# An image's weight scaling moved from GpSimd to VectorE, and a load wait moved behind the odd remainder

### What is the reference?

```python
xn = group_norm(x, groups=32, eps=1e-5)          # 16 channels a group, over all pixels
f  = relu(einsum('nchw,oc->nohw', xn, W_conv) + b_conv)      # 512 -> 128 channels
g  = relu(xn.mean((2, 3)) @ W_conv.T + b_conv)
kern1 = ((g[:, :, None] * wk  + bk ) * wck  + bck )          # 5 x 5, depthwise, per image
kern2 = ((g[:, :, None] * wk2 + bk2) * wck2 + bck2)          # 3 x 3, dilation 2
y1 = fuse(dw_conv(f, kern1)); y2 = fuse(dw_conv(f, kern2))   # 128 -> 256 channels each, + b_fuse
return x + concatenate([y1, y2], axis=1)
```

### Which lines change?

The Newton step and the product with the transposed weights run on VectorE, behind the reciprocal, which is taken twice (into SBUF and into PSUM). std, the second reciprocal, newton and rvec lie in a PSUM bank instead of SBUF. GpSimd splits all four tiles of its chunk in a row and then makes wn_lo. VectorE takes the statistics of tiles 1 and 2 in step j = 4 only behind the first add_y. In every step VectorE's wait for the load of the chunk that it takes statistics of stands behind the odd remainder, ahead of those statistics, where it stood ahead of the odd remainder.

```diff
@@ -43,7 +43,8 @@
 Y_START = 2
 BN = 6
 VAR_AT = 2 * CT
-NORM_STEPS = 1
+STEPS_AT = 3 * CT
+NORM_STEPS = 6
 NORM_FROM = 4
 EVEN, ODD = range(2)
 SEAM = HALO * W
@@ -131,11 +132,8 @@
         dev = sb("dev", [P, CT])
         dev2 = sb("dev2", [P, CT])
         var = sb("var", [P, CT])
-        std = sb("std", [P, CT])
         rstd = sb("rstd", [P, CT])
-        newton = sb("newton", [P, CT])
         pace = sb("pace", [P, CT])
-        rvec = sb("rvec", [P, CT])
         bconv_scaled = sb("bconv_scaled", [P, 1])
         shift_pair = sb("shift_pair", [P, CT, 2])
         wn = sb("wn", [P, CT, CM])
@@ -157,6 +155,9 @@
         even_bank = banks("even_bank")
         f_bank = banks("f_bank")
         small_bank = banks("small_bank")
+
+
+        std, rstd2, newton, rvec = [small_bank[:, a:a + CT] for a in range(STEPS_AT, STEPS_AT + 4 * CT, CT)]
 
         def band_view(b):
             return b[:, 0:2 * BAND].rearrange("p (k r w) -> p k r w", k=2, w=W)
@@ -191,8 +192,6 @@
         dev_ready = sem("dev_ready")
         dev2_ready = sem("dev2_ready")
         pair_step = sem("pair_step")
-        root_step = sem("root_step")
-        rstd_ready = sem("rstd_ready")
         wn_step = sem("wn_step")
 
         paced = sem("paced")
@@ -218,6 +217,7 @@
         t_done = sem("t_done")
         windows_read = sem("windows_read")
         sp_paced = sem("sp_paced")
+        dve_paced = sem("dve_paced")
         odd_done = sem("odd_done")
         even_done = sem("even_done")
         oh_ready = sem("oh_ready")
@@ -394,21 +394,6 @@
                 pool.tensor_tensor(pair_lo, shift_pair[:, :, :], pair_hi.bitcast(F32),
                                    ALU.subtract).then_inc(pair_ready, 1)
 
-            def refine_root(n):
-
-                pool.wait_ge(rstd_ready, n + 1)
-                pool.tensor_tensor(newton[:, :], rstd[:, :], rstd[:, :], ALU.mult).then_inc(root_step, 1)
-                pool.wait_ge(root_step, 4 * n + 1)
-                pool.tensor_tensor(newton[:, :], newton[:, :], var[:, :], ALU.mult).then_inc(root_step, 1)
-                pool.wait_ge(root_step, 4 * n + 2)
-                pool.sem_inc(paced, 1)
-                pool.tensor_scalar(newton[:, :], newton[:, :], -0.5, 1.5, ALU.mult, ALU.add).then_inc(root_step, 1)
-                pool.wait_ge(root_step, 4 * n + 3)
-                pool.tensor_tensor(rvec[:, :], newton[:, :], rstd[:, :], ALU.mult).then_inc(root_step, 1)
-                pool.wait_ge(root_step, 4 * n + 4)
-                factors = rvec[:, :].rearrange("p (t a) -> p t a", a=1).broadcast_to([P, CT, CM])
-                pool.tensor_tensor(wn[:, :, :], wconv_t[:, :, :], factors, ALU.mult).then_inc(wn_step, 1)
-
             def rest_of_weights(n):
                 pool.wait_ge(wnh_ready, n + 1)
                 pool.tensor_tensor(wn_lo[:, :, :], wn[:, :, :], wn_hi[:, :, :].bitcast(F32),
@@ -422,11 +407,8 @@
                         pass
                     elif j == NORM_FROM:
                         split_shift(n + 1)
-                        split_x(g, k, at, (0,))
-                        refine_root(n + 1)
-                        split_x(g, k, at, (1,))
+                        split_x(g, k, at)
                         rest_of_weights(n + 1)
-                        split_x(g, k, at, (2, 3))
                     else:
                         split_x(g, k, at)
                     if not final or j + CONV_LEAD < GROUPS:
@@ -466,8 +448,6 @@
 
             split_x(1, 1, CHUNK)
             split_shift(0)
-            pool.wait_ge(wconv_ready, 1)
-            refine_root(0)
             rest_of_weights(0)
             rest_of_f(0)
             split_x(2, 2, 2 * CHUNK)
@@ -480,7 +460,7 @@
         def _(act):
             def root(n):
                 act.wait_ge(var_ready, n + 1)
-                nc.scalar.activation(std[:, :], var[:, :], ACT.Sqrt).then_inc(std_ready, 1)
+                nc.scalar.activation(std, var[:, :], ACT.Sqrt).then_inc(std_ready, 1)
 
             def square_deviations(n):
                 act.wait_ge(dev_ready, n + 1)
@@ -690,9 +670,17 @@
                 nc.vector.scalar_tensor_tensor(var[:, :], small_bank[:, VAR_AT:VAR_AT + CT], EPS, grp[:, :, 1],
                                                ALU.add, ALU.add).then_inc(var_ready, 1)
 
-            def norm_reciprocal(n):
+            def norm_weights(n):
+
                 dve.wait_ge(std_ready, n + 1)
-                nc.vector.reciprocal(rstd[:, :], std[:, :]).then_inc(rstd_ready, 1)
+                nc.vector.reciprocal(rstd[:, :], std)
+                small(nc.vector.reciprocal(rstd2, std), n, 2)
+                small(nc.vector.tensor_tensor(newton, rstd[:, :], rstd2, ALU.mult), n, 3)
+                small(nc.vector.tensor_tensor(newton, var[:, :], newton, ALU.mult), n, 4)
+                small(nc.vector.tensor_scalar(newton, newton, -0.5, 1.5, ALU.mult, ALU.add), n, 5)
+                small(nc.vector.tensor_tensor(rvec, rstd[:, :], newton, ALU.mult), n, 6)
+                factors = rvec.rearrange("p (t a) -> p t a", a=1).broadcast_to([P, CT, CM])
+                nc.vector.tensor_tensor(wn[:, :, :], wconv_t[:, :, :], factors, ALU.mult).then_inc(wn_step, 1)
 
             for j in range(1, GROUPS):
                 dve.wait_ge(first_loaded[j], 16)
@@ -701,7 +689,7 @@
             norm_channels(0)
             norm_deviations(0)
             norm_variance(0)
-            norm_reciprocal(0)
+            norm_weights(0)
 
             dve.wait_ge(lines_ready, 1)
             dve.wait_ge(bands_zeroed, 1)
@@ -741,21 +729,21 @@
                 if norms and j == NORM_FROM:
                     norm_deviations(n + 1)
                 rest_of_band(even_bank, EVEN, even_split(g))
-                if stats_on:
-
-                    dve.wait_ge(x_loaded, loaded(image_ahead, k))
                 rest_of_band(odd_bank, ODD, odd_split(g))
                 if norms and j == NORM_FROM:
                     norm_variance(n + 1)
                 if stats_on:
+
+                    dve.wait_ge(x_loaded, loaded(image_ahead, k))
+                    dve.sem_inc(dve_paced, 1)
                     channel_stats(stats_at, k, (0,))
                 if norms and j == NORM_FROM:
-                    norm_reciprocal(n + 1)
-                if stats_on:
+                    norm_weights(n + 1)
+                elif stats_on:
                     channel_stats(stats_at, k, (1, 2))
                 add_y(g, 0, at, before)
                 if stats_on:
-                    ins = channel_stats(stats_at, k, (3,))
+                    ins = channel_stats(stats_at, k, (1, 2, 3) if norms and j == NORM_FROM else (3,))
                     if k == GROUPS - 1:
                         ins.then_inc(stats_done, 1)
                 if norms and j == NORM_FROM - 1:
```

### What did one profiled run look like?

One profiled execution on the slowest core, in us unless ns is written; L12 is line 12 of the kernel. 1 busy time (PEld: TensorE's weight loads), 2 busy tenths in 40 slices (PEclk: granted clock), 3 DMA queues, 4 the chain that ended last, 5 costly groups with the idle time before them and its releaser, 6 DMA issues.

```text
span 1968.1 us, 56953 instructions
## 1 busy us (share of the span) xinstructions
PE 1772.9 (90%) x19630; PEld 1549.0 (79%) x19630; DVE 1358.3 (69%) x2200; ACT 1269.1 (64%) x2179; POOL 1477.3 (75%) x1485
## 2 busy tenths in 40 slices
PE   1889999999999999999999999999999999999997
PEld 1777788787788877887877887887887877888886
DVE  7567677766677666676676676666777666777654
ACT  1656666666666666666666666666666666666673
POOL 5777777777777777777777877777777778777783
PEclk9999999999999999999999999999999999999999
DMA  7689999999989899899999999989999899999866
GB/s 243 167 232 267 267 270 279 276 260 266 267 260 300 257 263 271 260 263 290 269 270 264 263 270 283 265 260 268 264 290 265 261 270 263 262 299 266 262 186 195
DMA packets 646003, 514.49 MB, mean 261 GB/s; under 512 B 416224, under 2 KB 645856, under 8 KB 645984
## 3 DMA queue, kind: packets, MB, share of 16 engines
q1 hardware_dynamic: 645984, 514.25, 90.0%
HBM read 205.92 MB, written 205.52 MB: 209 GB/s over the span
## 4 chain that ended last, share of the span: by engine, by line
DMA 35%; PE 19%; POOL 16%; SPq 10%; issue 10%; ACT 5%; DVE 3%; POOLq 1%; ACTq 1%; DVEq 0%
DMA x_ring<-in_x_dram 34%; POOL x_lo L373 7%; POOL fp L380 6%; SPq L296 4%; PE y_banks L793 4%; SPq L309 3%; ACT x_hi L505 3%; PE y_banks L794 3%; PE y_banks L795 3%; POOL wn L410 2%; PE even_bank L848 2%; ACT fp L526 2%; DVE o_lo L720 2%; PE even_bank L849 2%; PE even_bank L850 2%
## 5 line engine op out<-in xcount | busy, mean ns | idle before, releaser
L373 POOL TENSOR_TENSOR x_lo<-x_ring,x_hi 128x448 fp32r<-128x448 f32 x896 | 928.9, 1067 | 315.8 <-ACT x_hi L505 315.6
L730 DVE SCALAR_TENSOR_TENSOR x_ring<-y_banks,bfuse,x_ring 128x896 f32 (+3 forms) x512 | 521.4, 1029 | 247.6 <-PE y_banks L795 245.2
L610 DVE BATCH_NORM_STATS2 stats<-x_ring 128x6 f32 (+1 forms) x896 | 512.7, 613 | 2.0 <-DMA x_ring<-in_x_dram 2.0
L380 POOL TENSOR_TENSOR fp<-f_pair,fp 128x896 f16<-128x896 f32 x224 | 425.8, 1901 | 92.2 <-ACT fp L526 92.2
L793 PE MATMUL y_banks<-o_hi,wfuse_hi 128*128 128x448 f32 x898 | 365.5, 407 | 87.7 <-DVE o_lo L720 85.1
L505 ACT ACTIVATE x_hi<-x_ring 128x448 fp32r (+1 forms) x896 | 444.1, 568 | 0.0
L848 PE MATMUL even_bank<-band_hi,ft 128*128 128x96 f16 (+3 forms) x3136 | 412.4, 204 | 34.9 <-DMA ft<-fp 34.9
L849 PE MATMUL even_bank<-band_lo,ft 128*128 128x96 f16 (+3 forms) x3136 | 409.9, 203 | 0.0
L850 PE MATMUL even_bank<-band_hi,ft 128*128 128x96 f16 (+3 forms) x3136 | 407.9, 202 | 0.0
L529 ACT ACTIVATE o_hi<-even_bank,o_scale 128x448 fp32r<-128x448 f32 x224 | 141.8, 633 | 411.7 <-PE even_bank L850 407.5
L848 PEld LDWEIGHTS even_bank<-band_hi,ft 128*128 128x128 f16 x3136 | 301.0, 99 | 131.5 <-issue 84.1
(11 more groups left out here) (106 smaller groups left out, 2723.8 us busy)
## 6 DMA issues: line engine op xcount, KB each, us to landing
x_ring<-in_x_dram SPq DMA_DIRECT2D x224, 896.0 KB, 6.4
out_dram<-x_ring SPq DMA_DIRECT2D x224, 896.0 KB, 4.7
ft<-fp SPq DMA_TRANSPOSE x224, 4.0
wconv_raw<-in_L_conv_W_conv_dram SPq DMA_DIRECT2D x1, 256.0 KB
wfuse_raw<-in_L_conv_W_fuse_dram SPq DMA_DIRECT2D x1, 128.0 KB
bfuse<-in_L_conv_b_fuse_dram SPq DMA_DIRECT2D x2, 0.5 KB
taps_row<-in_L_conv_wck_dram SPq DMA_DIRECT2D x2, 0.0 KB
taps_row<-in_L_conv_bck_dram SPq DMA_DIRECT2D x2, 0.0 KB
```

Source lines behind the costliest of these rows:

```text
L373: pool.tensor_tensor(x_lo[:, s, t, 0:CHUNK], x_ring[:, t, bass.ds(at, CHUNK)], x_hi[:, s, t, 0:CHUNK].bitcast(F32), ALU.subtract).then_inc ...
L380: pool.tensor_tensor(fp[:, 1, :], f_all, fp[:, 0, :], ALU.subtract).then_inc(fl_ready, 1)
L610: ins = nc.vector.bn_stats(stats[:, t, bass.ds(BN * k, BN)], x_ring[:, t, bass.ds(at, CHUNK)])
L730: ins = nc.vector.scalar_tensor_tensor(xs, y_halves[:, h, :, lo:hi], bfuse[:, h:h + 1], xs, ALU.add, ALU.add)
```

### How long did it take before?

| what | value |
|---|---|
| median of 3 executions | 1965.56 us (1965.55 to 1965.62) |
| profiled execution: own time; span | 1969.91 us; 1968.1 us |
| TensorE busy | 1772.9 us (90%) |
| GpSimd busy | 1477.3 us (75%) |
| VectorE busy | 1358.3 us (69%) |
| ScalarE busy | 1269.1 us (64%) |
| mean share of the DMA engines, by slice | mostly 0.8 to 0.9 and over |
| chain that ended last | DMA 35%, PE 19%, GpSimd 16%, SyncE's queue 10% |
| VectorE, 128x4 float32 operation of the norm (var, dev) | 151 to 162 ns |
| VectorE, 128x512 float32 product (wsq, in the setup) | 691 ns |
| VectorE, statistics of one tile | 613 ns |

### Faster or slower?

The edit saved 4.7% of the run time.

The kernel with the change takes 1871.81 us (median of 4, 1870.33 to 1874.72) against 1965.55 us; the ratio is 0.9527, 95% interval 0.951 to 0.9543, or 93.7 us less. In the profiled execution the span is 1873.0 us and its own time 1874.72 us.

A forecast was written before the change was run, and what follows sets the result against it. The prediction took loads to pace ordinary steps and GpSimd's chain of waits to lengthen one step per image. From 1965.6 us it took 62 us (GpSimd's order) and 8 us (moved wait), 70 us together: 1896 us, range 1866 to 1932 us.

The forecast's parts named there:

- Both terms of the sum: Over the loop: 62 us from GpSimd's order once an image, plus 8 us where TensorE is behind in ordinary steps.
- the GpSimd time in one step of each image: Newton step and product on GpSimd ahead of transpose, store and next load: 2.26 us, 31 times, 70 us at most.
- 2.0 us an image as kept: Step making the next image's weights: 2.0 of GpSimd's 2.26 us kept as gain, as wn_hi should not wait long.
- VectorE has room for the work: VectorE ahead of add_y: about 1.7 us added, 1.1 us of statistics leave, 1.42 us were idle, so it fits.
- the pace of the ordinary steps: Steps other than the weights' one, about 7.6 us apart: the load itself sets the pace, so the change buys nothing.
- the worth of the moved load wait: VectorE's load wait leaves the odd remainder, for which TensorE waited 85.1 us; helps where TensorE is behind, 8 us.
- One yardstick: Transpose to transpose in the long step of each image: 12.73 us, some 5.1 us over an ordinary step.

### Why the prediction held, and which of its steps did not

The prediction was 1896 us, 1866 to 1932 us, faster. The measured 1871.8 us lies inside the range, and the gain was 94 us instead of 70. Both terms of the sum were too small.

**The main cause is the GpSimd time in one step of each image, as forecast.** In the step that makes the next image's weights, GpSimd had a Newton step and a product, 2.26 us, in front of the work whose end releases the transpose, the store and the next load. The mean time from load to load there went from 12.52 to 10.26 us, 31 x 2.26 = 70 us. With 2.15 us of operations put back on GpSimd for nobody, and all else as in the changed kernel, the time rose from 1871.8 to 1930.4 us, 59 us. With the weights moved alone the kernel took 1883.5 us, 81 us less than before, and with the weights moved on top of the moved wait 67 us less (1938.7 to 1871.8); the forecast had counted 2.0 us an image as kept, 62 us.

**That the mean fell by just the 2.26 us is luck.** Like compared with like, the weights' step lost 2.05 us with the weights moved alone (12.52 to 10.47 us, TensorE at the full clock in that step in both). The work put back cost its own length, 2.15 us, in images with the full clock (9.63 to 11.78 us). The changed kernel's 10.26 us is a mean of 12 images at 9.63 us and 17 images at 10.70 us in which TensorE was granted 1.2 GHz.

**That VectorE has room for the work was right.** The forecast put about 1.7 us of new operations into idle time there. It spoke of six small ones at 0.2 us and a product of 0.69 us, which would be 1.9 us; five are new, as one of the two reciprocals was there before, and from the second reciprocal to the end of the product the trace has 1.69 us (1061.27 to 1062.96). ScalarE waited for the product once, for 1.9 us. Two more such products behind it left the time at 1870.2 us. On GpSimd the product had taken 1.04 us. The Trainium skill, "GPSIMD Engine Reference", section "Elementwise — side-by-side cycle accounting", has a float32 addition of 2048 elements take 1.96 times as long on GpSimd as on VectorE; the direction agrees, the product of 512 elements here gives 1.04 / 0.69 = 1.5.

**The step that failed is the pace of the ordinary steps, and with it the worth of the moved load wait: 8 us in the forecast, 26 us measured alone.** The forecast said that ordinary steps are paced by the load and gain nothing. With the wait moved alone the kernel took 1938.7 us, 26 us less; on top of the moved weights it gave 12 us (1883.5 to 1871.8). Between the profiled executions, 1969.91 and 1934.75 us, lie 35 us: 26 us in 31 images from the steps other than that of the weights (7.85 to 7.71 us on average) and 9 us from the step of the weights (12.52 to 12.23 us).

The ordinary steps were not all at the pace of the load. In the kernel before, SyncE's queue still had to wait for the last load to land in only 110 steps, about half of them, 59.1 us in all; in the others something else had held it longer. With the wait moved alone it waited in 140 steps, 118.9 us. And in 13 of 29 images one ordinary step took 8.3 to 8.9 us. The windows of the kernel before around such a step:

```profile
1070.00:1071.00 1.00, 0.00 (x0) 0.00 (x0) 0.36 (x1) 0.78 (x2) 1.00 (x2) 1.00 1.29 261
1071.00:1072.00 1.00, 0.54 (x3) 0.52 (x4) 1.00 (x3) 0.00 (x0) 1.00 (x2) 1.00 0.75 155
1072.00:1073.00 1.00, 1.00 (x5) 0.67 (x3) 0.91 (x2) 0.80 (x1) 0.28 (x1) 0.68 0.99 373
1073.00:1074.00 1.00, 1.00 (x23) 0.89 (x22) 0.54 (x1) 0.15 (x1) 0.68 (x1) 0.50 1.01 299
```

TensorE had waited 2.1 us for the odd remainder, which VectorE held back behind its load wait, and was then granted 1.2 GHz; the load after that came 8.54 us behind its predecessor (1079.80 to 1088.34) instead of 7.7. The kernel before had 13 such stretches in its loop, all in the same step of an image. The seven steps of an image with one took 60.2 us, of an image without one 59.0 us; 13 x 1.2 is some 15 us (an estimate). No run removed the stretches of that kernel and nothing else, so that the clock made the difference there is read from the trace and not shown by an experiment. The forecast never looked at the clock.

**The parts do not add up: they share the gain of the ordinary steps, and the clock takes the rest.** They save 26 and 81 us alone, 94 us together. In the ordinary steps the moved wait alone gave 26 us in the profiles, the moved weights alone 24 us, and both together 24 us. With the weights moved alone there was no stretch at 1.2 GHz in the loop, though the wait stood in its old place: that version had this gain already, and some 15 us of it can be the stretches of the kernel before. So on top of the weights the moved wait has nothing left to gain there. In the step of the weights the two gave 9 and 64 us alone and 70 us together, but 90 us (12.52 to 9.63 us) with the clock kept up.

With both parts TensorE runs ahead and waits once an image, 2.1 us on average, for the channel statistics, which now stand behind the load wait; 17 stretches at 1.2 GHz followed, in the step of the weights, where the load intervals are then 10.2 to 11.2 us instead of 9.3 to 9.8. With that wait filled by 18 matmuls for nobody, the clock stayed at 2.4 GHz, the interval fell to 9.63 us and the kernel took 1858.4 us, 13 us less. The Trainium skill, "TensorE: Matmul & The Clock Gate", section "What's actually happening", says that the clock of TensorE is gated by how busy the engine has lately been; the windows here agree, with 1.00 through and after the filled wait and 0.50 behind the idle one, though the same idle time was not followed by the low clock in every image.

**One yardstick was loose.** The forecast read the excess of the weights' step from transpose to transpose, 12.73 us. In the changed kernel the transpose before it is issued early and that distance is 11.52 us (1056.35 to 1067.87), while from load to load it is 10.44 us. The load distance, which paces the kernel, measures the gain.

Why the work put back on GpSimd returned 59 us and not 70 follows from the same two things: it was 2.15 us long, 67 us in 31 images, and there were 10 stretches at 1.2 GHz instead of 17, at 1.07 us each 8 us less (an estimate). It was one placing, between the first and the second tile. What makes the clock fall in one image and not in the next is open.

### What carries over to other kernels?

Look for the one step in a period that is longer than the others, and for the in-order engine whose work releases the next transfers in it: an engine at 75% busy set the end here, in one step of seven. Moving work off that engine is worth about its length there, if the other engine has room at that place. When a wait is moved, follow it to where it is waited for next, and read the granted clock behind TensorE's idle places, since parts of a change can share one clock stretch and so fail to add up.

### What was not expected of the hardware?

- In the kernel before TensorE sat idle for 1.9 to 2.3 us at the same place in every image; 1.2 GHz followed in 13 of 29 images, with an idle time no longer (2.06 us on average) than in the 16 others (2.10 us). In the kernel after the 17 images with 1.2 GHz had the longer idle time on average (2.40 us against 1.83 us), but the two overlap; their load intervals do not (10.2 to 11.2 us, 9.3 to 9.8 us).
- Matmuls for nobody, 2.30 us an image in a wait of TensorE, took 13 us off the kernel.
- Small 128x4 operations with operands in PSUM took 158 to 169 ns on VectorE, against 193 to 200 ns for the like in SBUF on GpSimd; the product with its factors in PSUM took 686 ns, no longer than the 691 ns of a product with both operands in SBUF.
